# An audio tower on one core: the shift of a softmax exponential computed on VectorE instead of ScalarE

## The edit

VectorE multiplies minus the maximum by `einv` directly behind its maximum, after waiting on its own semaphore for the maximum and for `einv`. ScalarE's activation that did this multiplication, and its wait for the maximum, are gone; its exponential now waits for VectorE's shift.

```diff
             dve.tensor_reduce(self.minus_max[g][:], self.sums[g][:, t % 2, :], AX_X, ALU.max, negate=True)\
                 .then_inc(self.max_ok[g], 1)
+            dve.wait_ge(self.max_ok[g], (S - 1) * x + t + 1)
+            if t:
+                dve.wait_ge(self.einv_ok[g], (S - 1) * x + t)
+            dve.tensor_tensor(self.shift[g][:], self.minus_max[g][:], self.einv[g][:, t % 2:t % 2 + 1], ALU.mult)\
+                .then_inc(self.shift_ok[g], 1)
...
         if t:
             act.wait_ge(self.einv_ok[g], (S - 1) * x + t)
         if t < S - 1:
-            act.wait_ge(self.max_ok[g], (S - 1) * x + t + 1)
-            act.activation(self.shift[g][:], self.minus_max[g][:], ACT.Identity, scale=inverse)\
-                .then_inc(self.shift_ok[g], 1)
             act.wait_ge(self.shift_ok[g], (S - 1) * x + t + 1)
             act.activation(self.expo[g][:], total, ACT.Exp, bias=self.shift[g][:], scale=inverse,
                            accum_out=self.esum[g][:]).then_inc(self.hexp_ok[g], 1)
```

## The program it belongs to

```python
def rec_step(carry, inp):
    R, h = carry
    zt, kt, vt, bt = inp
    qh = jax.nn.softmax(h, axis=-1)
    v_old = jnp.einsum('bhij,bhj->bhi', R, kt)
    R = R + (bt * (vt - v_old))[..., :, None] * kt[..., None, :]
    h = zt + jnp.einsum('bhij,bhj->bhi', R, qh)
    return ((R, h), h)
_, hs = jax.lax.scan(rec_step, (R0, h0), (z, rk, rv, rbeta))
```

## Baseline

| | value |
|---|---|
| median of three runs | 7416.83 us |
| profiled execution: time, span | 7415.29 us, 7413.1 us |
| PE, PEld busy | 5931.8 us (80%), 5236.9 us (71%) |
| ACT busy | 4590.6 us (62%) |
| DVE busy | 4391.6 us (59%) |
| POOL busy | 4139.8 us (56%) |
| L376, the shift on ACT, x630 | 184.7 us busy, mean 293 ns |
| tile stage, 2100 to 3000 us: PE, DVE, ACT, POOL busy | 715.72, 647.37, 591.95, 759.26 us of 900 |
| feed-forward stage, 5900 to 6500 us: PE, DVE, ACT, POOL busy | 450.88, 373.64, 411.61, 313.87 us of 600 |
| feed-forward stage, 5450 to 6700 us: table loads of ACT at L379, x85 | 109.1 us, mean 1283 ns |
| the same stretch: PE's idle time at L1589 that ended with ACT's Gelu (L1633) | 168.4 us |
| chain that ended last, share of the span: L317 on DVE; L379 on ACT without a tile's name | 3.6%; 0.9% |

### Its profile

One profiled execution on the slowest core, in us unless ns is written; L12 is line 12 of the kernel. 1 busy time (PEld: TensorE's weight loads), 2 busy tenths in 40 slices (PEclk: granted clock), 3 DMA queues, 4 the chain that ended last, 5 costly groups with the idle time before them and its releaser, 6 DMA issues. The chain is left out here.

```text
span 7413.1 us, 270100 instructions
## 1 busy us (share of the span) xinstructions
PE 5931.8 (80%) x110960; PEld 5236.9 (71%) x110960; DVE 4391.6 (59%) x8175; ACT 4590.6 (62%) x12584; POOL 4139.8 (56%) x1564
## 2 busy tenths in 40 slices
PE   8898878787788787788777887785678777778999
PEld 6777767666677666677666776675577666668888
DVE  3222277777677776677777676775456665673222
ACT  4444466666666666666666666665777676764444
POOL 0000059888488888488888488885356555550000
PEclk9999989899899998899888998887889888889999
DMA  2222332232322322322231422224101011000000
GB/s 43 50 42 44 60 99 53 58 71 71 104 51 45 96 70 41 107 51 68 68 71 32 116 51 66 69 65 124 38 19 42 14 45 45 16 14 20 17 17 11
DMA packets 778799, 404.41 MB, mean 55 GB/s; under 512 B 687242, under 2 KB 728468, under 8 KB 772116
## 3 DMA queue, kind: packets, MB, share of 16 engines
q1 hardware_dynamic: 777620, 387.35, 21.8%
HBM read 188.07 MB, written 178.19 MB: 49 GB/s over the span
## 5 line engine op out<-in xcount | busy, mean ns | idle before, releaser
L317 DVE TENSOR_REDUCE sums<-prod 128x64 f32<-128x4288 f32 (+31 forms) x640 | 1950.9, 3048 | 864.6 <-issue 596.0
L290 POOL TENSOR_TENSOR prod<-KU,expo 128x3840 f32<-128x3840 f32 x160 | 1154.8, 7217 | 0.0
L290 POOL TENSOR_TENSOR prod<-SA,expo 128x3840 f32<-128x3840 f32 x160 | 1153.5, 7209 | 0.0
L1589 PE MATMUL ffn_dn<-ffn_w,ffn_hid 128*128 128x128 f32 x6400 | 881.2, 297 | 238.0 <-ACT ffn_hid L1633 232.2
L1589 PEld LDWEIGHTS ffn_dn<-ffn_w,ffn_hid 128*128 128x128 f32 x6400 | 861.5, 211 | 285.5 <-ACT ffn_hid L1633 227.8
L1633 ACT ACTIVATE ffn_hid<-ffn_up,ffn_b 128x256 f32<-128x256 f32 x1600 | 663.1, 474 | 591.8 <-PE ffn_up L1578 588.3
L275 POOL TENSOR_TENSOR prod<-KU,expo 128x576 f32<-128x576 f32 (+11 forms) x240 | 708.5, 2966 | 544.8 <-ACT expo L379 544.3
L765 PE MATMUL xps<-X,PQ 64*64 64x64 f32 x20480 | 893.1, 230 | 130.9 <-ACT PQ L1132 90.4
L792 PE MATMUL ring<-PQ 64*64 64x64 f32 x20480 | 901.5, 228 | 101.6 <-ACT kqT L1117 72.4
L765 PEld LDWEIGHTS xps<-X,PQ 64*64 64x64 f32 x20480 | 780.6, 145 | 219.0 <-issue 218.5
L1578 PE MATMUL ffn_up<-ffn_x2T,ffn_w 128*128 128x256 f32 x3200 | 837.3, 406 | 57.5 <-ACT ffn_hid L1633 55.8
(11 more groups left out here) (126 smaller groups left out, 10639.1 us busy)
## 6 DMA issues: line engine op xcount, KB each, us to landing
s_scratch<-level SPq DMA_DIRECT2D x640, 128.0 KB, 2.7
SA<-s_scratch SPq DMA_DIRECT2D x20, 2048.0 KB, 14.7
KU<-s_scratch SPq DMA_DIRECT2D x20, 2048.0 KB, 9.7
rk_scratch<-soft SPq DMA_DIRECT2D x160, 128.0 KB, 2.6
rkrow<-soft SPq DMA_DIRECT2D x80, 256.0 KB, 2.4
u_scratch<-X SPq DMA_DIRECT2D x160, 128.0 KB, 2.7
z_scratch<-zrow SPq DMA_DIRECT2D x160, 128.0 KB, 2.7
h_scratch<-Z SPq DMA_DIRECT2D x80, 256.0 KB, 3.1
```

Of the source, the lines that this page charges most:

```text
L290: pool.tensor_tensor(self.value_columns(g, t, m, D), self.state_of(g, t)[:, m:D, :], self.expo[g][:, m:D].unsqueeze(2).to_broadcast([P, D ...
L317: dve.tensor_reduce(self.sums[g][:, t % 2, :], self.value_columns(g, t, 0, columns(t)).rearrange("p s d -> p d s"), AX_X, ALU.add).then_in ...
L1589: last = pe.matmul(dn[e % 2][:, k * IN:(k + 1) * IN], hid[e % 2][:, f, k * P:(k + 1) * P], w2[:, e, f, :], start=(f == 0), stop=(f == FC - 1))
```

## Measured

The edit cost 2.0% of the run time.

The changed kernel took 7554.51 us (median of four runs, 7546.93 to 7567.96) against 7410.43 us (median of four) for the kernel before: a ratio of 1.0202, with a 95% interval of 1.0189 to 1.0215. It is 144 us slower.

What follows compares the result with a forecast made beforehand. No single engine was taken to bound the tile stage; the step's own chain sets much of the pace. Gains of 40 us there and 50 us in the feed-forward stage, 90 us off 7416.83, gave 7327 us, range 7250 to 7400.

Steps and rivals of the forecast that it cites:

- A one-column VectorE operation takes 0.15 us there: Tile stage, maximum's end to exponential's start: with two hand-overs of 0.03 us the new stretch is about 0.21 us.
- the step's chain: Tile stage: sums through maximum, shift and exponential to next products set much of the pace; ScalarE idled 471 us for the maximum.
- The saved hand-over: Tile stage, maximum to exponential: 0.15 us less per step, 76 us over 504 steps, half counted: 40 us.
- The table load: Feed-forward stage: the exponential's 1.28 us load would fall into the wait for the sums; some 50 loads, 50 us counted.
- The strongest way to the other side: VectorE's extra 0.25 us in each of 630 steps delays masks and sums, load stays: 7470 us; chance of slower 0.07.

## Looking back

### Why the prediction was wrong

The forecast was 7327 us, a gain; the kernel lost 144 us. The step that failed is the price of the new VectorE operation: "A one-column VectorE operation takes 0.15 us there". That price was read from a reciprocal, which has one input. The new operation multiplies two tiles that both lie in SBUF. Its median is indeed 0.16 us, but its mean is 0.54 us: 177 of its 630 instances took over 0.25 us, every one of them beside a GpSimd operation and 161 until within 0.12 us of the end of one. They lost 241 us in all beyond 0.16 us each, and up to 6.6 us at once. This hold-up is the main cause of the slowdown: with the same multiplication written with one tensor input and a per-partition scalar, nothing else changed, no instance took over 217 ns and the kernel took 0.9964 of the time of the kernel before (7374.31 us), instead of 1.0202 (7554.51 us). Some of the loss appears as a lower clock of TensorE, 0.894 in the changed kernel against 0.901 both before and with the one-input form; how much of the time that is no run separates.

The warning stood in the profile before. GpSimd was busy 759.26 of 900 us in a stretch of the tile stage, so a VectorE operation of that form often had to meet it. And VectorE already had such a line, the router's multiplication of two SBUF tiles of 128x16. Its view in the kernel before, in ns:

```profile
L1766 DVE TENSOR_TENSOR ffn_prob<-ffn_lexp,ffn_linv x40: 174/175/6532, 5168.1 to 7368.1; 128x16 f32<-128x16 f32 x40
```

A median of 175 ns and a maximum of 6532 ns is the same signature. The longest one again lay beneath a product of GpSimd, as the timeline of the kernel before shows:

```profile
5736.63 6.90 POOL L290 TENSOR_TENSOR prod<-SA,expo 128x3840 f32<-128x3840 f32 x1
...
5736.93 6.53 DVE L1766 TENSOR_TENSOR ffn_prob<-ffn_lexp,ffn_linv 128x16 f32<-128x16 f32 x1
```

It went unnoticed, since the duration was taken from the nearest row by size, and not from the nearest by form.

Point by point:

- That the step's chain sets much of the pace was right, and it turned against the kernel. With ScalarE's own shift kept and the multiplication's output unused, the two-input form cost 53 us more than the one-input form; with the exponential waiting for the output, about 176 us.
- The saved hand-over was forecast at 0.15 us per step and is 0.13 us where GpSimd is idle. Its effect on the tile stage was put at 40 us. With the one-input form, whose median is 214 ns, the hand-over has a median of 0.34 us against 0.42 us before, 0.08 us saved, and the stage ended 22.7 us earlier (5131.6 against 5154.3 us, in profiles taken on two occasions on which the kernel before differed by 11 us). The direction holds for that form, and the term was too large. A one-input multiplication added to VectorE's list without taking anything from ScalarE cost 27 us, and the forecast had set nothing in the sum against that.
- The table load was forecast to slide under the wait for the sums, for 50 us. It did not: in the changed kernel ScalarE was idle 96.8 us in front of 90 loads from 5450 to 6700 us. The evidence for it was a load at an activation with one wait, while the changed exponential has two, for the normaliser and for the shift. With the first of them taken away from the one-input kernel, as the second implies it, the loads did run ahead of the wait, the kernel took 7331.54 us instead of 7374.31 us, and 38 us of the 55 us between the two profiles lay behind the tile stage. That a load can run ahead of a wait was right, the condition for it was missed.
- The strongest way to the other side named was VectorE's list growing by 0.25 us a step, with 7470 us, a loss of 53 us. VectorE did make the rest late, but mainly by being held up, and the loss of 144 us was nearly three times as large.
- The one-input form with a single wait, at 7331.54 us or 0.9903 of the kernel before, comes close to the 7327 us that were forecast, but by luck as far as the number goes. It is another kernel, and its gain on the kernel before, taken beside it at 7399.15 us, is 68 us where 90 us were forecast.

### What to carry to other kernels

Price a new operation by a row of the same form, that is of the same count of tensor inputs in SBUF, and look at the maximum of that row and not only at its mean: on VectorE beside a busy GpSimd, a 128x1 multiplication of two SBUF tiles took up to 6.73 us, and its twin with a per-partition scalar never over 0.217 us. Before work is moved onto an engine on the critical chain, ask what other engine it will meet there. And give an activation that needs a table load a single wait where one semaphore already implies the other: the load then fills the wait instead of following it.

### What was not expected of the hardware

- The one-input form is slower by itself when nothing holds it up, with a median of 214 ns against 160 ns, and the kernel is about 176 us faster with it.
- A VectorE operation of one value per partition can take 6.73 us beneath a GpSimd operation of 7.38 us. The reduction of the maximum that started 0.26 us earlier, beneath the same GpSimd operation, kept to its 0.22 us.
- With one wait in front of the exponential its 1.28 us table load ran before the wait, with two it ran after them: 1.5 us of idle time in front of 80 loads with one wait, 114.7 us in front of 82 loads with two.
- In the tile stage, where the exponential needs no table load, the redundant wait made the step slower too: with it, the hand-over from the maximum to the exponential had a median of 0.34 us, without it 0.28 us.
